# Rebuilding the lists of tokens of a mixture of experts in shorter operations and in quarters

### What does this kernel compute?

```python
xf = x.reshape(-1, 128)                       # 8192 tokens
cap = int(1.5 * 8192 / 48)                    # 256 tokens an expert
logits = xf @ Wr.T
vals, idx = jax.lax.top_k(logits.T, cap)      # each expert's list of tokens
w = jax.nn.softmax(vals, axis=-1)
xg = xf[idx]                                  # gather
h = gelu(einsum('ecd,esdm->ecsm', xg, W1) + b1)
y = einsum('ecsm,esmk->ecsk', h, W2) + b2
y = y.reshape(48, cap, 128) * w[..., None]
out = zeros_like(xf).at[idx.reshape(-1)].add(y.reshape(-1, 128))
```

### Which lines change?

The one-hot tiles are made directly from 16-bit integer digits, without the casts to bf16. The low digit's is laid out digit first and made by 16 operations of 128x512; the high digit's, both weighings and the 64 matmuls of `invert` go in quarters of 16 tiles. The tile number comes from a small constant, so the fill of `tile_full` is gone. `put` works on bf16 with the two parts of the token number side by side, and they are joined behind it instead of ahead of it. A Gelu ahead of the first expert is added. The second list's scans wait until expert 0's gather is sent, and its ranks still stand ahead of the first turning of rows. One quarter is placed beside one expert; the third list's steps come two experts later, and the gather of expert 8 is issued one expert later, together with that of expert 9. The diff, cut to its core:

```diff
-    ("code", [P, 16, 8], BF16, "code"),
+    ("code", [P, 16, 8], I16, "code"),
     ("part", [P, 1], F32, "part"),
-    ("tile_no", [P, NTILE], BF16, "tile_no"),
+    ("tile_no", [P, NTILE, 8], BF16, "tile_no"),
     ("e_mask", [P, 2, 8], F32, "e_mask"),
-    ("place", [P, 16, P], F32, "place"),
+    ("place", [P, 2 * 16, P], BF16, "place"),
...
-    HT = NTILE // 2
+    QT = NTILE // 4
...
-        coded = sb("coded", [P, NTILE, 2, 128], BF16)
-        search_home = coded[:, :, :, :].rearrange("p t a e -> p (t a e)")
+        coded = sb("coded", [P, 2, 16, NTILE, 8], BF16)
...
-        slot = sb("slot", [P, NTILE, 8], I32)
-        digit = sb("digit", [P, 2, NTILE, 8], I32)
-        slot_a = sb("slot_a", [P, NTILE, 8], BF16)
-        slot_b = sb("slot_b", [P, NTILE, 8], BF16)
-        tile_full = sb("tile_full", [P, NTILE, P], BF16)
+        slot = sb("slot", [P, NTILE, 8], I16)
+        digit = sb("digit", [P, 2, NTILE, 8], I16)
         hot_a = sb("hot_a", [P, NTILE, 16, 8], BF16)
-        hot_b = sb("hot_b", [P, NTILE, 16, 8], BF16)
-        token = sb("token", [P, 16, 8])
-        spread = sb("spread", [P, 16, 2, 8])
+        hot_b = sb("hot_b", [P, 16, NTILE, 8], BF16)
+        spread = sb("spread", [P, 16, 2, 2, 8], BF16)
+        low = sb("low", [P, 8, 2])
+        warm = sb("warm", [P, 1])
         slot_token = sb("slot_token", [P, NE1, 2], U32)
...
+            def ahead(e):
+
+                if e == LEAD:
+                    return ()
+                if e == LEAD + 1:
+                    return 2 * LEAD, 2 * LEAD + 1
+                return (e + LEAD,) if e + LEAD < NE1 else ()
...
             pool.wait_ge(rows_done, 16)
-            for e in range(LEAD):
+            gather(0)
+            pool.sem_inc(first_sent, 1)
+            for e in range(1, LEAD):
                 gather(e)
             for e in range(NE1):
                 add(e)
-                if e + LEAD < NE1:
-                    gather(e + LEAD)
+                for n in ahead(e):
+                    gather(n)
...
-            def code_part(q, hf):
-                act.wait_ge(hots, 2 * q + hf + 1)
-                act.activation(coded[:, half(hf), 0, :], hot_b[:, half(hf), :, :].rearrange("p t a e -> p t (a e)"),
-                               ACT.Copy, scale=part[:, 0:1]).then_inc(coded_s, 1)
+            def code_part(q, k):
+                act.wait_ge(hots, q + 1)
+                act.activation(coded[:, 0, :, quarter(k), :], hot_b[:, :, quarter(k), :], ACT.Copy,
+                               scale=part[:, 0:1]).then_inc(coded_s, 1)
...
-            act.activation(tile_full[:, :, :], tile_no[:, :].unsqueeze(2).to_broadcast([P, NTILE, P]),
-                           ACT.Copy).then_inc(filled, 1)
-            code_part(0, 0)
-            code_part(0, 1)
+            for k in range(4):
+                code_part(0, k)
+            act.activation(warm[:, :], part[:, :], ACT.Gelu)
...
-                code_part(1, 0) if e == 0 else None
-                code_part(1, 1) if e == 2 else None
+                for k in range(4):
+                    code_part(1, k) if e == min(k + 1, 3) else None
                 for q, k in steps(e):
-                    code_part(q, 0) if k == 6 else None
-                    code_part(q, 1) if k == 8 else None
+                    at = 6 if q == 2 else 4
+                    code_part(q, k - at) if at <= k < at + 4 else None
...
-            def invert(q, hf):
-                if hf == 0:
+            def invert(q, k):
+
+                if k == 0:
                     wait(pe, slotted, q)
-                pe.wait_ge(coded_s, 2 * q + hf + 1)
-                pe.wait_ge(tiled, 2 * q + hf + 1)
-                for t in range(hf * HT, (hf + 1) * HT):
+                pe.wait_ge(coded_s, 4 * q + k + 1)
+                pe.wait_ge(highs, 4 * q + k + 1)
+                pe.wait_ge(tiled, 4 * q + k + 1)
+                for t in range(k * QT, (k + 1) * QT):
                     ins = pe.matmul(o_ps[:, 0:256], hot_a[:, t, :, :].rearrange("p a e -> p (a e)"),
-                                    coded[:, t, :, :].rearrange("p a e -> p (a e)"),
+                                    coded[:, :, :, t, :].rearrange("p c b e -> p (c b) e"),
                                     start=t == 0, stop=t == NTILE - 1)
                 ins.then_inc(inverted, 1)
 
             def put(q):
                 pe.wait_ge(grouped, q + 1)
                 for b in range(16):
-                    ins = pe.matmul(i_ps, place[:, b, :], spread[:, b, :, :].rearrange("p h e -> p (h e)"),
+                    ins = pe.matmul(o_ps[:, 256:288], place[:, b, :], spread[:, b, :, :, :].rearrange("p c h e -> p (c h e)"),
...
-            invert(0, 0)
-            invert(0, 1)
+            for k in range(4):
+                invert(0, k)
             put(0)
             rank(1)
             turn(0)
@@ -1793,17 +1804,18 @@
                 up(e, 1)
                 down(e - 1) if e else None
                 turn(e + 1) if e + 1 < NE1 else None
+                for q, k in steps(e):
+                    rank(q) if k == (5 if q == 2 else 3) else None
+                put(1) if e == 5 else None
                 up(e, 2)
                 turn_back(e - 1) if e else None
                 up(e, 3)
-                invert(1, 0) if e == 1 else None
-                invert(1, 1) if e == 3 else None
-                put(1) if e == 4 else None
                 for q, k in steps(e):
-                    rank(q) if k == 3 else None
-                    invert(q, 0) if k == 7 else None
-                    invert(q, 1) if k == 9 else None
+                    for n in range(4):
+                        invert(q, n) if k == (min(n + 8, 10) if q == 2 else n + 6) else None
                     put(q) if k == 11 else None
+                for k in range(4):
+                    invert(1, k) if e == min(k + 2, 4) else None
...
-            def chain(q):
+            def keep(q):
                 by_expert = [tests[:, k, :, :].rearrange("p t e -> p e t") for k in range(4)]
                 wait(dve, ranked, q)
                 dve.tensor_tensor(kept[:, 1, :, :], by_expert[3], by_expert[0], ALU.mult)
                 own(dve.tensor_tensor(kept[:, 0, :, :], by_expert[2], by_expert[1], ALU.add))
+
+            def chain(q):
...
-                dve.tensor_single_scalar(digit[:, 0, :, :], slot[:, :, :], 4, ALU.arith_shift_right)
+                dve.tensor_single_scalar(digit[:, 0, :, :], slot[:, :, :], -16, ALU.bitwise_and)
                 own(dve.tensor_single_scalar(digit[:, 1, :, :], slot[:, :, :], 15, ALU.bitwise_and))
-                dve.tensor_copy(slot_a[:, :, :], digit[:, 0, :, :])
-                own(dve.tensor_copy(slot_b[:, :, :], digit[:, 1, :, :]))
-
-            def hot(which, slot_d, hf):
-                return dve.tensor_tensor(which[:, half(hf), :, :],
-                                         slot_d[:, half(hf), :].unsqueeze(2).to_broadcast([P, HT, 16, 8]),
-                                         code[:, :, :].unsqueeze(1).to_broadcast([P, HT, 16, 8]), ALU.is_equal)
-
-            def heat(q, k):
-
-                if k == 0:
-                    wait(dve, inverted, 2 * q)
-                    hot(hot_a, slot_a, 0)
-                    own(hot(hot_b, slot_b, 0))
-                    dve.sem_inc(hots, 1)
-                if k == 1:
-                    with_tile(0)
-                    hot(hot_a, slot_a, 1)
-                if k == 2:
-                    own(hot(hot_b, slot_b, 1))
-                    dve.sem_inc(hots, 1)
-                    with_tile(1)
-
-            def with_tile(hf):
-                dve.tensor_tensor(coded[:, half(hf), 1, :], hot_b[:, half(hf), :, :].rearrange("p t a e -> p t (a e)"),
-                                  tile_full[:, half(hf), :], ALU.mult).then_inc(tiled, 1)
+
+            def hot_low(q):
+                wait(dve, inverted, 4 * q)
+                for b in range(16):
+                    ins = dve.tensor_scalar(hot_b[:, b, :, :], digit[:, 1, :, :], float(b), None, ALU.is_equal)
+                own(ins)
+                dve.sem_inc(hots, 1)
+
+            def hot_high(q, k):
+                dve.tensor_tensor(hot_a[:, quarter(k), :, :],
+                                  digit[:, 0, quarter(k), :].unsqueeze(2).to_broadcast([P, QT, 16, 8]),
+                                  code[:, :, :].unsqueeze(1).to_broadcast([P, QT, 16, 8]),
+                                  ALU.is_equal).then_inc(highs, 1)
+
+            def with_tile(q, k):
+                dve.tensor_tensor(coded[:, 1, :, quarter(k), :], hot_b[:, :, quarter(k), :],
+                                  tile_no[:, quarter(k), :].unsqueeze(1).to_broadcast([P, 16, QT, 8]),
+                                  ALU.mult).then_inc(tiled, 1)
+
+            def mark_tile(q, k):
+                hot_high(q, k)
+                with_tile(q, k)
 
             def collect(q):
-                dve.wait_ge(inverted, 2 * q + 2)
```

(83 more changed lines are left out.)

### What did one profiled run look like?

The page is one execution under the profiler, slowest core; times in us unless marked ns, Lnnn a source line. Parts: engine busy times, 40 slices in busy tenths (PEclk is TensorE's granted clock), DMA queues, the critical chain, the costliest instruction groups (busy, mean ns, idle before and its releaser), DMA issues. The chain is left out here.

```text
span 3811.3 us, 68315 instructions
## 1 busy us (share of the span) xinstructions
PE 3323.9 (87%) x25505; PEld 2335.0 (61%) x25505; DVE 2706.4 (71%) x4099; ACT 2209.2 (58%) x4247; POOL 2780.0 (73%) x1790
## 2 busy tenths in 40 slices
PE   3788888888887999999999999999999999557786
PEld 1344444444444687778878877777877877435553
DVE  4888888888895666766677667766676666784541
ACT  5788888888873455555555555555555555114443
POOL 3777777777773788887888788878887888006886
PEclk9999999999998999999999999999999999887887
DMA  3000000001000000000000000000000000103444
GB/s 125 28 28 33 28 28 33 28 28 33 28 29 7 11 7 4 4 7 7 7 2 7 7 7 2 7 7 7 2 7 7 7 4 4 37 6 68 85 83 71
DMA packets 75448, 88.60 MB, mean 23 GB/s; under 512 B 17696, under 2 KB 56224, under 8 KB 75040
## 3 DMA queue, kind: packets, MB, share of 16 engines
q1 hardware_dynamic: 56736, 69.82, 6.0%
q0 software_dynamic: 18432, 14.95, 2.7%
HBM read 68.23 MB, written 16.52 MB: 22 GB/s over the span
## 5 line engine op out<-in xcount | busy, mean ns | idle before, releaser
L1041 POOL TENSOR_SCALAR b_probs<-b_probs,b_inv 128x512 f32<-128x512 f32 x1024 | 1583.2, 1564 | 366.5 <-DVE b_inv L1198 364.7
L1077 ACT ACTIVATE b_probs<-b_s_ps,b_neg_max 128x512 f32<-128x512 f32 x1024 | 694.4, 693 | 648.6 <-DVE b_neg_max L1193 648.6
L341 POOL TENSOR_TENSOR choice_place<-a_h,a_c_row 128x1024 f32<-128x1024 f32 x256 | 544.6, 2132 | 222.0 <-DVE a_h L686 216.7
L1193 DVE TENSOR_REDUCE b_neg_max<-b_s_ps 128x2 f32<-128x1024 f32 x512 | 601.9, 1216 | 68.2 <-PE b_s_ps L1355 68.1
L781 PE MATMUL a_y_ps<-choice_place,a_ident_f 128*128 128x512 f32 x1024 | 530.5, 643 | 101.0 <-POOL choice_place L341 80.6
L686 DVE TENSOR_TENSOR_SCAN a_h<-key_home,a_drive 128x1024 f32<-128x1024 f32 x256 | 584.3, 2283 | 25.3
L1367 PE MATMUL b_pt_ps<-attention_ident,b_probs 128*128 128x128 f32 x4096 | 558.7, 279 | 12.7 <-POOL b_probs L1041 10.6
L1367 PEld LDWEIGHTS b_pt_ps<-attention_ident,b_probs 128*128 128x128 f32 x4096 | 438.5, 141 | 146.0 <-issue 97.7
L1355 PE MATMUL b_s_ps<-b_k_t,b_q_t 64*128 64x256 f32 x4096 | 513.7, 390 | 1.9 <-ACT b_probs L1077 1.9
L1379 PEld LDWEIGHTS b_o_ps<-b_probs_t,b_v 128*64 128x64 f32 x8192 | 441.9, 137 | 114.9 <-ACT b_probs_t L1084 72.8
L1379 PE MATMUL b_o_ps<-b_probs_t,b_v 128*64 128x128 f32 x8192 | 503.8, 276 | 0.0
(11 more groups left out here) (230 smaller groups left out, 4744.7 us busy)
## 6 DMA issues: line engine op xcount, KB each, us to landing
a_c_row<-a_c_rows SPq DMA_DIRECT2D x64, 512.0 KB, 3.8
c_w<-in_e_w SPq DMA_DIRECT2D x48, 256.0 KB, 2.7
out<-x_all SPq DMA_DIRECT2D x16, 256.0 KB, 2.3
token_rows<-b_xl SPq DMA_DIRECT2D x16, 256.0 KB, 2.3
c_w<-in_e_w SPq DMA_DIRECT2D x48, 64.0 KB, 2.8
token_rows<-x_all SPq DMA_DIRECT2D x1, 1536.0 KB, 11.5
c_xg<-token_rows,c_slot_token POOLq DMA_INDIRECT x96, 2.8
out<-c_yw,c_slot_token POOLq DMA_INDIRECT x96
```

What stands on the lines that cost most here:

```text
L341: pool.tensor_tensor(hc[:, n % 2, :, :], h[:, n % 4, :, :], c_row[:, n, :].unsqueeze(1).to_broadcast([P, 2, SEQ]), ALU.mult).then_inc(hc_m ...
L1041: pool.tensor_scalar(probs[:, g % 4, h, :], probs[:, g % 4, h, :], inv[:, g % 4, h:h + 1], None, ALU.mult).then_inc(evened, 1)
L1077: ins = act.activation(probs[:, g % 4, h, :], s_ps[:, g % 2, h, :], ACT.Exp, bias=neg_max[:, g % 2, h:h + 1], accum_out=sums[:, g % 2, h:h ...
L1193: dve.tensor_reduce(neg_max[:, g % 2, :], s_ps[:, g % 2, :, :], AX.X, ALU.max, negate=True).then_inc(maxed, 1)
```

### How fast was the old version?

| what | before |
|---|---|
| measured time, median of 3 | 3816.54 us (3815.71 to 3818.05) |
| profiled execution: time, span | 3813.07 us, 3811.3 us |
| granted clock of TensorE, mean | 0.952 |
| GpSimd, busy over the span | 2780.0 us, 73% |
| GpSimd in 3565 to 3585 us | 15.80 us of 20 |
| adds, L1637: 96 instructions | 173.9 us, mean 1812 ns |
| gathers, L1627: 96 instructions | 120.4 us, mean 1255 ns |
| first instruction of list 0's building (L1859) | starts at 3383.79 us |
| first adds of experts in a stretch without list work | 3717.19, 3723.61 us: 6.42 us apart |
| a gather with no list work beside it (3569.74 us) | 0.97 us |
| last adds (expert 47) | start at 3799.42 us |

### What was expected?

The prediction took GpSimd, with two adds and two gathers an expert, to set the last layer's end. Its terms 8 - 3 + 5 + 13 + 10 = 33 us off 3816.5 gave 3783 us, range 3769 to 3801.

### Faster or slower?

New time over old: 0.9908, so faster.

| kernel | median, us | range of runs, us | ratio to before, 95% interval |
|---|---|---|---|
| before (same runs) | 3817.30 | 3815.71 to 3818.26 | 1 |
| changed | 3782.65 | 3776.50 to 3785.99 | 0.9908 [0.9892, 0.9924] |

The change takes 34.7 us off. The profiled execution of the changed kernel took 3784.63 us and spans 3782.8 us. Everything ahead of the last layer is the same work, and it ended 4.4 us later in this profile (the first `kept` operation starts at 3388.18 us, before at 3383.79; the profiled execution of before, 3813.07 us, was itself 4.2 us under its median). In the seven profiles of the changed kernel and its variants that operation starts between 3385.26 and 3388.18 us. So the table measures from the first `kept` operation on. An expert's time is the start of its first add.

A forecast was written before the change was run, and what follows sets the result against it.

The forecast's parts named there:

- The first list: Serial path up to the first gather: shorter ScalarE and matmul tail, bf16 put of about 1.5 us, no casts; 8 us gained.
- The held-back scans and the first expert: Scans of list 1 delay the first turning, 3 us lost; first add some 5 us sooner beyond the list's gain.
- The first nine experts: Expert 0 to 9: quarters, Gelu table loaded ahead and later list 2 give about 7.9 us an expert, 13 us gained.
- The later lists: Last layer, GpSimd setting the end: shorter VectorE operations cut 10.8 us more per list to about 7.5; 10 us over three.
- The fear that sixteen operations in a row keep GpSimd out: GpSimd kept out for their whole 4 us; with slow matmuls, gains cancelled, about 3825 us; chance of slower 0.03.
- The fear that strided reads slow the matmuls: Matmuls on the path at half speed; with GpSimd kept out, gains cancelled, about 3825 us; chance of slower 0.03.
- the sum: Whole kernel: 8 - 3 + 5 + 13 + 10 = 33 us off 3816.5, so 3783.5 us.

### Why the prediction of 3783 us came out right, and where its reasons did not

The kernel took 3782.65 us against 3817.30 before, ratio 0.9908 [0.9892, 0.9924]; 33 us had been forecast to go, and 34.7 went. The main cause is that the building of the lists holds up GpSimd, which issues two gathers and two adds an expert, for less time. First, the serial path to the first gather is 9.0 us shorter. Second, beside the experts the lists take less of VectorE in one piece and less of TensorE: with VectorE's long operations and a longer `put` (3.4 us a list, where the 32-bit one took 3.8 in the later lists) both put back for lists 1 to 5 the kernel took 3801.34 us, 15.3 us under before, where the changed kernel is 36.4 us under in the mean of two sets. That is 21.1 us.

How this divides over the experts is only in part shown. By the two profiles the gain is 9.0 us up to the first gather, 1.5 from there to expert 0's add, 12.1 over the first nine experts, 9.5 over lists 3, 4 and 5, and 0.7 behind them. The kernel with both put back gives up 12.9 us over lists 3, 4 and 5, but 0.7 of the 12.1 over the first nine experts. For those the cause is read from the trace alone.

- **The first list: 8 us forecast, 9.0 measured.** To the first gather it took 27.8 us instead of 36.8. `put` in bf16 took 0.58 us, not the 1.5 estimated, instead of 4.63; the one-hot work to the last matmul of `invert` took 15.0 us instead of 18.9; the step from ranks to one-hot work became 1.1 us shorter without the casts.
- **The held-back scans and the first expert: -3 and +5 us forecast, 1.5 measured together, with both terms too large.** The first turning of rows came 33.0 us after the first `kept` operation instead of 40.9, so that the late scans cost it 1.0 us and not 3; expert 0's second gather instruction beside them took 1.87 us instead of 0.96. From the turning to the first add it took 10.8 us instead of 13.2, which is 2.4 us and not 5. The Gelu table loaded ahead gave nothing of it: the first Gelu starts 2.48 us after the turning in both kernels, since the load of 1.28 us had run beside the first matmuls. ScalarE's piece of 3.70 us, which stood between expert 0's Gelus before, now comes behind its result.
- **The first nine experts: 13 us forecast, 12.1 measured, and only a part of the reason is borne out.** ScalarE's long pieces and the long halves of `invert` were named as what stood between the experts, and quarters and a later third list as the cure. With ScalarE's pieces back in halves, at the new places, the kernel took 3783.20 us: nothing. For `invert` the trace speaks: TensorE's blocks for the lists take 20.8 us of the chain of waits over this stretch before, and 2.8 us changed (8.8 in a second profile); 5.4 of the 20.8 are the 32-bit `put`, which had not been named. `invert` in halves was not put back, so this is not shown by an experiment. With `put` made 2.9 us longer a list the stretch took 76.0 us instead of 72.8; with VectorE's long operations it took 70.5. The later third list is no gain over before: started two experts sooner, the kernel took 3791.72 us, 9.5 us more, with one wait of 7.46 us at expert 4, but only since the changed kernel finishes the second list an expert later than before. The kernel before started it sooner and had no such wait.
- **The later lists: 10 us forecast, 9.5 measured (12.8 in a second profile), and this is the step that failed.** It said that GpSimd alone sets the pace, and that halving VectorE's operations takes a third off the stalls. The stalls fell by more: over experts 9 to 33, GpSimd's 96 instructions took 137.0 us instead of 153.0, where about 125 is what they take without list work (24 experts of 1.62 + 1.58 + 1.02 + 0.97 us), so that over half of the excess went. But 6.2 us of that came back as idle time, which the sum didn't have, and TensorE's saving, which it didn't have either, was worth time. With `put` made 2.9 us longer a list again the kernel took 3790.20 us, 7.9 us more, although GpSimd's instructions stayed as short (136.4 us). With VectorE's long operations alone it took 3790.64 us, 8.4 us more, and with both 3801.34, 21.1 us more. A ring fits this: a gather goes out only behind the add of four experts before, the result needs TensorE, ScalarE and VectorE, and the add needs the result. Whether delays in GpSimd and in TensorE draw on one and the same slack stays open, since the 4.8 us by which both together cost more than the sum are not clear of the noise.
- **The fear that sixteen operations in a row keep GpSimd out didn't come true, but something beside it did.** The adds that ran wholly beside them in lists 3 to 5 lasted 1.62 to 1.74 us, against 1.62 and 1.58 without list work; the sixteen themselves took 4.0 us beside GpSimd and 3.3 alone. These 3.3 to 4.1 us did hold ScalarE, which stood before the first quarter's weighing for 12.8 us in three lists (none before), and through it TensorE and the next add: 3.8 us at the worst. How much would come back if that weighing stood one expert later was not tried.
- **The fear that strided reads slow the matmuls fell:** 119 ns each against 115, at a granted clock of 1.00 in both.

So the total is right in part by luck: the first expert's two terms were both too large, with opposite signs, and in the later lists stalls that fell by more than forecast were offset by idle time that the sum didn't have.

Beside VectorE's long operations GpSimd's instructions last longer: an add of 1.62 us took 3.22 beside one of 2.28 us that had started 0.55 us earlier, so that it was lengthened by 1.60 us of the 1.73 that the operation had left. This agrees with the Trainium skill, page "SBUF — State Buffer", section "Who interferes with whom": a VectorE instruction with two inputs in SBUF contends with a GpSimd instruction that reads SBUF, and the second to start waits for the whole of the first. All the long operations here are of that kind. The same section says that `tensor_scalar` in a 2-port mode blocks GpSimd as fully. Whether the sixteen operations of 128x512 run in such a mode no run here shows; that they took 4.0 us beside GpSimd's instructions and 3.3 without any, and lengthened the adds that ran wholly beside them by 0.12 us at most, does show that the two hold each other up there too, by 0.7 us over the sixteen.

### What carries over to other kernels?

Where one engine issues all transfers and another holds it up, count the holds instruction by instruction (the same 96 took 153 us and then 137), but don't stop there: idle time that appears when they shrink is a sign that other engines share in setting the pace, and then a saving on them counts too. Put back each of two suspects alone and then both: 8.4 and 7.9 us were near the noise here, 21.1 us was clear of it. Look also at where an experiment gives the time back: this one did so in the later lists and not in the first nine experts. A loss that a variant of the new kernel shows need not be a gain over the old one. And ask of every new short series of operations which engine already stands waiting for its end.

### What did the runs show that was not expected?

- Sixteen VectorE operations of 128x512 from int16 to bf16 take 3.3 us in a row, 0.21 each, and 4.0 beside GpSimd's instructions, where two tensor-tensor operations of 128x4096 for the same tile take 4.6. Beside the sixteen GpSimd's adds of 1.62 us took 1.62 to 1.74; beside a single long operation one grew to 3.22.
- Time that one engine's holds cost can be hidden in a profile by waits that shrink: with the long operations back, GpSimd was busy 12.2 us longer over experts 9 to 33, and its waits for results shrank by 11.4 (12.8 to 1.4 in the adds' row).
- `put` in bf16 fell to an eighth (4.63 to 0.58 us for 16 calls), not to the third that was estimated.
